# Stage heads: first dense tiles loaded in the mixing stage, and one attention area for both batches

## The diff under test

In the mixing stage SyncE waits for the first stores of o, then loads the first two tiles of o (`oin` now stands beside the early weights); `wb` moves to the dense block. In the dense block the transposes of tile 0 stand ahead of the one-column matmuls of the bias, the high and low cut of tile 0 ahead of that of `wa`, and the wait for the rows behind the first normalisation. Both batches share one set of attention tiles, with `q` and `t` among them. The first batch's query pass cuts a ninth block, the second batch's first tokens, into `q_hi[:, 0]` and `q_lo[:, 0]`, and then loads the second batch's two weights into `q`. The attention blocks end without the wait for the last store; the gates stage waits for it at its fifth turn.

```diff
                 early.load_weights(sp)
+                for s in range(2):
+                    sp.wait_ge(o_out[s], 32)
+                for s in range(2):
+                    early.load_o(sp, s)
                 clear_used(sp)
...
-        self.wb = ph.sb("wb", [P, F1 // P, D])
+        self.oin = ph.sb("oin", [P, 2, U, D])
...
+    def load_o(self, sp, i):
+        ox = self.o_d.rearrange("b n (y x) d -> (b n) x y d", x=2)
+        for c in range(2):
+            sp.dma_start(self.oin[c * N:(c + 1) * N, i % 2], ox[i * self.U:(i + 1) * self.U, c].rearrange("u y d -> y u d")).then_inc(self.o_in[i % 2], 16)
...
                 def load(i):
-                    reach(sp, o_turned, i - 1)
                     reach(sp, added1, i - 1)
-                    for c in range(2):
-                        sp.dma_start(oin[c * N:(c + 1) * N, i % 2], ...).then_inc(in_[i % 2], 16)
+                    if i >= 2:
+                        sp.wait_ge(o_turned, i - 1)
+                        early.load_o(sp, i)
                     sp.dma_start(xres[:, i % 2], ...).then_inc(in_[i % 2], 16)
                 load(0)
                 for dst, n in rows:
                     sp.dma_start(dst[:, :], early.rows[n]).then_inc(rows_in, 16)
                 load(1)
+                sp.dma_start(wb[:, :, :], k_rows(early.w2)).then_inc(wb_in, 16)
...
             # TensorE
                 pe.wait_ge(early.w_in, 16 * len(early.loads))
-                for f in range(MT):
-                    for k in range(KT):
-                        mm = pe.matmul(ps_m[:, f, 0:1], wa[:, k, f * P:(f + 1) * P], b1nc[:, k:k + 1], ...)
-                mm.then_inc(b1_turned, 1)
...
                 turn_o(0)
+                for f in range(MT):
+                    for k in range(KT):
+                        mm = pe.matmul(ps_m[:, f, 0:1], wa[:, k, f * P:(f + 1) * P], b1nc[:, k:k + 1], ...)
+                mm.then_inc(b1_turned, 1)
...
             # VectorE
-                for j, (lo, full, hi) in enumerate(((wo_lo, wo, wo_hi), (wa_lo, wa, wa_hi))):
-                    dve.wait_ge(w_hi_cut, j + 1)
-                    nc.vector.tensor_tensor(lo, full, hi, ALU.subtract).then_inc(w_cut, 1)
-                dve.wait_ge(b1_turned, 1)
-                nc.vector.tensor_tensor(b1s[:, :], ps_m[:, :, 0], b1c[:, :], ALU.add).then_inc(b1_made, 1)
-                dve.wait_ge(rows_in, 16 * len(rows))
-                nc.vector.tensor_tensor(hbr[:, :], b1nr[:, :], b2r[:, :], ALU.add).then_inc(hbr_made, 1)
+                dve.wait_ge(w_hi_cut, 1)
+                nc.vector.tensor_tensor(wo_lo, wo, wo_hi, ALU.subtract).then_inc(w_cut, 1)
...
                 keep_oT_lo(0)
+                dve.wait_ge(w_hi_cut, 2)
+                nc.vector.tensor_tensor(wa_lo, wa, wa_hi, ALU.subtract).then_inc(w_cut, 1)
+                dve.wait_ge(b1_turned, 1)
+                nc.vector.tensor_tensor(b1s[:, :], ps_m[:, :, 0], b1c[:, :], ALU.add).then_inc(b1_made, 1)
...
                         normalise(H_LN, i, hn[:, i % 2], h0[:, i % 2])
+                    if i == 0:
+                        dve.wait_ge(rows_in, 16 * len(rows))
+                        nc.vector.tensor_tensor(hbr[:, :], b1nr[:, :], b2r[:, :], ALU.add).then_inc(hbr_made, 1)
...
+class SecondKeyWeights:
+        self.mt, self.wv = (shared.q[:, j, :].rearrange("p (k d) -> p k d", k=KT) for j in range(2))
+        self.gb, self.kb0, self.bvr = shared.small[:, 0:KT], shared.small[:, 2 * KT:2 * KT + 1], shared.bvr
+    def cut_hi(self, act):
+        act.wait_ge(self.shared.w_in, 32)
+        self.nc.scalar.copy(self.mt_hi[:, :, :], self.mt).then_inc(self.mt_hi_cut, 1)
+        self.nc.scalar.copy(self.wv_hi[:, :, 0:D], self.wv).then_inc(self.wv_hi_cut, 1)
+        self.nc.scalar.copy(self.wv_hi[:, :, D:D + 2], self.shared.ends[:, :, :]).then_inc(self.wv_hi_cut, 1)
...
         # keys and values, SyncE
                     if b > 0:
-                        keys.load_tokens(sp, xlT_d, b * T, 0)
-                        keys.load_folded(sp)
-                        keys.load_values(sp)
                         keys.load_tokens(sp, xlT_d, b * T, 1)
                     for n in range(2, NBLK):
-                        sp.wait_ge(x_cut, n - 1)
+                        reach(sp, x_cut, n - 1 - FIRST)        # FIRST = 0 if b == 0 else 1
                         keys.load_tokens(sp, xlT_d, b * T, n)
                     clear_used(sp)
-                    sp.wait_ge(keys.ident_in, 16)
...
         # queries, SyncE
+                    if b == 0 and n == NBLK - 1:
+                        sp.wait_ge(q_cut, BLOCKS - 2)          # BLOCKS = NBLK + 1 - b
+                        for j, src in enumerate((FOLDED["mt"], k_rows(wvT))):
+                            sp.dma_start(q[:, j, :].rearrange("p (k d) -> p k d", k=KT), src).then_inc(shared.w_in, 16)
                     sp.wait_ge(added, (n + 1) * KB)
                     sp.dma_start(t2_d[b, rows, :].rearrange("(u p) d -> p u d", p=P), t[:, :, :]).then_inc(t2_out, 16)
                 clear_used(sp)
-                sp.wait_ge(t2_out, 16 * NBLK)
...
         # gates, SyncE
                     if i == 4:
+                        sp.wait_ge(FOLDED["area"].t2_out, B * (T // 512) * 16)
                         early.load(sp)
```

More of the change, by code:

```diff
@@ L772, in open @@
         self.w_in = ph.sem("w_in")
+        self.o_in = [ph.sem(f"o_in{s}") for s in range(2)]
+        self.w2 = w2
         def col(v):
@@ L1001, in _ @@
                 pe.wait_ge(early.w_in, 16 * len(early.loads))
-                for f in range(MT):
-                    for k in range(KT):
-                        mm = pe.matmul(ps_m[:, f, 0:1], wa[:, k, f * P:(f + 1) * P], b1nc[:, k:k + 1], start=(k == 0), stop=(k == KT - 1))
-                mm.then_inc(b1_turned, 1)
                 def turn_o(i):
-                    pe.wait_ge(in_[i % 2], (i // 2 + 1) * 48)
+                    pe.wait_ge(o_in[i % 2], (i // 2 + 1) * 32)
                     reach(pe, oT_kept, i)
@@ L1040, in _ @@
                 turn_o(0)
+                for f in range(MT):
+                    for k in range(KT):
+                        mm = pe.matmul(ps_m[:, f, 0:1], wa[:, k, f * P:(f + 1) * P], b1nc[:, k:k + 1], start=(k == 0), stop=(k == KT - 1))
+                mm.then_inc(b1_turned, 1)
                 for i in range(LAST + 1):
@@ L1065, in _ @@
                         pe.wait_ge(mT_made, n * 2 + 2)
+                        pe.wait_ge(wb_in, 16)
                         reach(pe, added3, n)
@@ L1107, in _ @@
                 keep_oT_hi(0)
+                nc.scalar.copy(wa_hi[:, :, :], wa[:, :, :]).then_inc(w_hi_cut, 1)
                 for i in range(LAST + 1):
@@ L1264, in _, with __init__ @@
                         nc.gpsimd.tensor_tensor(hb[:, i % 4], hg[:, i % 2], both(hbr), ALU.add).then_inc(hb_made, 1)
+class AttentionArea:
+    def __init__(self, nc, stack):
+        ph = Phase(nc, stack, "at", side="right")
+        n_keys, vw = T // P, D + 2
+        self.ident = ph.sb("ident", [P, P])
+        self.k_hi, self.k_lo = (ph.sb(n, [P, KT, T], F32R) for n in ("k_hi", "k_lo"))
+        self.v_hi, self.v_lo = (ph.sb(n, [P, n_keys, vw], F32R) for n in ("v_hi", "v_lo"))
+        self.q_hi, self.q_lo = (ph.sb(n, [P, 2, KT, 512], F32R) for n in ("q_hi", "q_lo"))
+        self.kb = ph.sb("kb", [P, n_keys])
+        self.q = ph.sb("q", [P, KT, 512])
+        self.t = ph.sb("t", [P, 4, D])
+        self.small = ph.sb("small", [P, 2 * KT + 1])
+        self.ends = ph.sb("wv_ends", [P, KT, 2])
+        self.bvr = ph.sb("bvr", [P, D])
+        self.t2_out, self.w_in = ph.sem("t2_out"), ph.sem("w_in")
@@ new lines, with __init__, load_tokens, cut_lo @@
+class SecondKeyWeights:
+    def __init__(self, nc, stack, shared):
+        ph = Phase(nc, stack, "kw1")
+        self.nc, self.shared = nc, shared
+        self.mt, self.wv = (shared.q[:, j, :].rearrange("p (k d) -> p k d", k=KT) for j in range(2))
+        self.gb, self.kb0, self.bvr = shared.small[:, 0:KT], shared.small[:, 2 * KT:2 * KT + 1], shared.bvr
+        self.mt_hi, self.mt_lo = (ph.sb(n, [P, KT, D], F32R) for n in ("mt_hi", "mt_lo"))
+        self.wv_hi, self.wv_lo = (ph.sb(n, [P, KT, D + 2], F32R) for n in ("wv_hi", "wv_lo"))
+        self.xs = ph.sb("xs", [P, 2, KT, 512])
+        self.x_in = [ph.sem(f"x_in{s}") for s in range(2)]
+        self.mt_hi_cut, self.mt_cut, self.wv_hi_cut, self.wv_cut = (ph.sem(n) for n in "mt_hi_cut mt_cut wv_hi_cut wv_cut".split())
+    def load_tokens(self, sp, xlT_d, t0, n):
+        sp.dma_start(self.xs[:, n % 2], xlT_d[:, :, t0 + n * 512:t0 + (n + 1) * 512].rearrange("k p t -> p k t")).then_inc(self.x_in[n % 2], 16)
+    def cut_hi(self, act):
[3 more added lines that the diff above has]
+        self.nc.scalar.copy(self.wv_hi[:, :, D:D + 2], self.shared.ends[:, :, :]).then_inc(self.wv_hi_cut, 1)
+    def cut_lo(self, dve):
+        dve.wait_ge(self.mt_hi_cut, 1)
```

(191 more changed lines are left out.)

396 lines of the change are left out of this document (196 added, 200 removed).

## What the kernel has to compute

```python
o = o.reshape(b, n, n, D) @ W_out
h = layer_norm(x + o, ln_agg_g, ln_agg_b)
m = relu(h @ W1 + b1) @ W2 + b2
x = layer_norm(m + h, ln2_g, ln2_b)
t = tokens(x)
q, k, v = (ln(t) @ W.T + bias for each of Wq, Wk, Wv)      # 4096 x 256 in each batch
t = t + softmax(q @ k.T / 16) @ v
# behind it: a recurrent layer over the 4096 tokens, with three gates
```

## Where the time went without the edit

| what | value |
|---|---|
| median of 3 runs | 3816.36 us (3816.0 to 3819.65) |
| profiled execution, own time | 3818.34 us |
| its span | 3816.5 us |
| mean granted TensorE clock | 0.978 |
| PE busy | 3493.4 us (92%) |
| DVE busy | 2918.6 us (76%) |
| ACT busy | 2444.4 us (64%) |
| POOL busy | 1309.3 us (34%) |

### Profiler output for the unedited kernel

The page is one execution under the profiler, slowest core; times in us unless marked ns, Lnnn a source line. Parts: engine busy times, 40 slices in busy tenths (PEclk is TensorE's granted clock), DMA queues, the critical chain, the costliest instruction groups (busy, mean ns, idle before and its releaser), DMA issues. The chain is left out here.

```text
span 3816.5 us, 81795 instructions
## 1 busy us (share of the span) xinstructions
PE 3493.4 (92%) x30707; PEld 2953.6 (77%) x30707; DVE 2918.6 (76%) x4371; ACT 2444.4 (64%) x6220; POOL 1309.3 (34%) x735
## 2 busy tenths in 40 slices
PE   8878888888879988999999989999999979899987
PEld 7755555555559977888888878888888878788886
DVE  4679999999968865777777766777777767677887
ACT  4548888888855545666666655666666633677775
POOL 0009999999955541000000001000000024222254
PEclk9989999999989989999999999999999989999999
DMA  5674111211124321000000010000000046555575
GB/s 147 196 207 108 44 39 44 64 41 44 39 69 135 118 93 46 18 18 17 18 18 12 12 53 17 18 18 17 18 18 12 12 153 211 170 144 143 143 227 166
DMA packets 199348, 294.39 MB, mean 77 GB/s; under 512 B 17920, under 2 KB 155520, under 8 KB 195968
## 3 DMA queue, kind: packets, MB, share of 16 engines
q1 hardware_dynamic: 189824, 282.08, 24.7%
q10 hardware_dynamic: 9216, 8.39, 0.6%
HBM read 197.87 MB, written 92.54 MB: 76 GB/s over the span
## 5 line engine op out<-in xcount | busy, mean ns | idle before, releaser
L737 POOL TENSOR_TENSOR mx_big<-mp_lvs,mx_big 128x1280 f32<-128x1280 f32 (+1 forms) x224 | 709.9, 3239 | 282.3 <-ACT mp_lvs L657 277.5
L712 DVE TENSOR_TENSOR mx_big<-mp_psL,mx_big 128x2816 f32<-128x2816 f32 (+1 forms) x224 | 691.4, 3145 | 21.2 <-PE mp_psO L602 18.3
L664 ACT ACTIVATE mp_cut<-mp_psO,mx_mask 128x128 f32<-128x128 f32 x2048 | 553.1, 405 | 140.1 <-PE mp_psO L602 110.2
L602 PE MATMUL mp_psO<-mx_big,mp_pair 128*16 128x256 f32 x8192 | 498.5, 383 | 110.8 <-DVE mx_big L712 84.9
L1538 PE MATMUL sv_psO<-at_v_hi,sv_p_hi 128*128 128x258 f32 x2048 | 584.0, 285 | 13.5 <-DVE sv_p_lo L1626 10.3
L1557 ACT ACTIVATE sv_S<-sv_psS,at_kb 128x512 f32<-128x512 f32 x512 | 353.0, 689 | 372.1 <-PE sv_psS L1512 294.3
L1538 PE MATMUL sv_psO<-at_v_lo,sv_p_hi 128*128 128x258 f32 x2048 | 578.6, 282 | 0.0
L1538 PE MATMUL sv_psO<-at_v_hi,sv_p_lo 128*128 128x258 f32 x2048 | 577.7, 282 | 0.0
L1601 DVE TENSOR_TENSOR sv_run<-sv_run,sv_S 128x512 f32<-128x512 f32 x448 | 313.3, 699 | 289.2 <-ACT sv_S L1557 289.2
L602 PEld LDWEIGHTS mp_psO<-mx_big,mp_pair 128*16 128x16 f32 x8192 | 324.7, 127 | 249.2 <-DVE mx_big L712 136.9
L1538 PEld LDWEIGHTS sv_psO<-at_v_hi,sv_p_hi 128*128 128x128 f32 x2048 | 386.2, 189 | 43.1 <-DVE sv_p_lo L1626 21.1
(11 more groups left out here) (288 smaller groups left out, 7724.1 us busy)
## 6 DMA issues: line engine op xcount, KB each, us to landing
re_xg<-xg SPq DMA_DIRECT2D x192, 384.0 KB, 3.3
xg<-ga_xg SPq DMA_DIRECT2D x32, 768.0 KB, 4.0
att<-mx_big SPq DMA_DIRECT2D x16, 1024.0 KB, 6.7
mp_pair<-att SPq DMA_DIRECT2D x128, 128.0 KB, 2.9
mx_big<-rv SPq DMA_DIRECT2D x14, 1024.0 KB, 11.9
fr_xr<-in_x SPq DMA_DIRECT2D x16, 512.0 KB, 4.7
fr_xl<-in_x SPq DMA_DIRECT2D x32, 256.0 KB, 4.2
rv<-fr_rvs SPq DMA_DIRECT2D x16, 512.0 KB, 3.2
```

What stands on the lines that cost most here:

```text
L602: mm = pe.matmul(psO[32 * j:32 * j + 2 * H, c % 2, q, :], pair[:, s, :, :, c * YC + y], Z[:, c % 2, y, :], start=True, stop=True, tile_pos ...
L664: ins = nc.scalar.activation(cut[:, s, c, :, h * DK:(h + 1) * DK], psO[:, c % 2, :, h * DK:(h + 1) * DK], ACT.Copy, scale=mask[:, h:h + 1])
L712: nc.vector.tensor_tensor(Z[:, c % 2, 0:m], psL[:, s, 0:D].unsqueeze(1).broadcast_to([P, m, D]), rv_place(big, seventh, b, c)[:, 0:m], ALU ...
L737: nc.gpsimd.tensor_tensor(Z[:, c % 2, m:YC], lvs[:, s, :].unsqueeze(1).broadcast_to([P, YC - m, D]), rv_place(big, seventh, b, c)[:, m:YC] ...
```

## On the chip

Change in run time: -0.41%.

| what | before | after |
|---|---|---|
| median | 3816.18 us (6 runs, 3813.91 to 3819.65) | 3800.75 us (6 runs, 3797.3 to 3806.51) |
| ratio to before | | 0.9959, 95% interval 0.9947 to 0.9972 |
| profiled execution, own time | 3818.34 us | 3802.11 us |
| its span | 3816.5 us | 3800.3 us |

The change makes the kernel 15.4 us (0.40%) faster. The page itself hardly moves: 92% of the span on TensorE in both, every other share within one point. The difference has to be read seam by seam, a seam being the place where the block of one stage ends and the next begins.

What follows compares the result with a forecast made beforehand. The prediction placed the savings at three seams where every compute engine idles, with what paces the stages untouched. Gains 7.2 + 7.8 + 1.6 = 16.6 us, added work nothing to 0.5 us, gave 3800 us, range 3795 to 3807.

Steps and rivals of the forecast that it cites:

- three gains: Savings at the dense head, second batch's head and gates head: 7.2 + 7.8 + 1.6 = 16.6 us.
- added work: One more GpSimd cut and three small DVE copies, in idle time, costing nothing to 0.5 us.
- Dense head: Dense block's start: tile already there, rows' wait behind the first normalisation; first sum at 1105.1 instead of 1112.35, gain 7.2 us.
- The step that named what paces it next: Dense head: TensorE's order sets the pace, four transposes then 16 one-column matmuls, 1097.6 to about 1102.3, then products.
- Second batch's head: Second batch's attention start: 2 us after the store's issue, then the weight's cut, 1.4 us; matmuls near 2253.6, gain 7.8 us.
- The second block of tokens: Second batch's head: loaded at the block's start, needs about 6 us to be cut, hidden behind the first block's matmuls.
- Gates head: Gates block's start: store to first load falls from 3.30 us to 1.7, gain 1.6 us.
- The way to the other side: Attention loop: 512 steps each 50 ns longer, 25.6 us, giving 3825 us; slower by over 0.2% had chance 0.04.

Runs made afterwards that it cites:

- the dense part alone: Kernel before plus only the first o tiles loaded in mixing and the new order at the dense head; 3809.24 us, ratio 0.9979.
- the attention part alone: Kernel before plus only the shared attention area, early second-batch tokens and weights, and no last-store wait at a query block's end; 3809.53 us, ratio 0.9981.
- the eight traces: Profiles of the kernel before (3816.18 us), the changed kernel (3800.75 us) and six follow-up kernels with parts alone or pieces of the change undone or moved.
- the four with the same dense code: Changed kernel, dense part alone, store's wait put back, and late cut; dense stage's last stretch 25.76, 27.18, 25.76 and 27.19 us.

## Review

### Why the prediction was right, and where it missed

The prediction summed three gains to 16.6 us, set the added work at nothing to 0.5 us, and gave 3800 us; measured were 15.4 us and 3800.75 us. That the time fits better than the gain is luck: two terms were off, by 0.6 and 0.7 us, and the median before moved by 0.2 us with more runs, inside runs of the changed kernel that lie up to 9.2 us apart. The main cause of the gain is that three blocks no longer begin with waits that work of the block before could cover, and the two parts of the change, run apart, show it: with the dense part alone the kernel took 3809.24 us, with the attention part alone 3809.53, against 3817.69 before, that is 8.45 and 8.16 us.

- **Dense head, forecast 7.2 us.** Measured 7.4: the first sum stands 7.29 us after the block's first instruction instead of 14.73. The step that named what paces it next was right too: transposes and one-column matmuls on TensorE ran from 1097.29 to about 1101.6 and the products right behind them. With the wait for the five broadcast rows put back in front, the first sum stood at 13.84 us, and with the tiles loaded late again at 11.25 us. Both halves of this part were needed, which the prediction priced as one term.
- **Second batch's head, forecast 7.8 us.** Measured 7.2. The mechanism was right and one size was off: for semaphore clears and barrier behind the store 2 us were allowed, and it took 2.47. Its own terms, the store's issue at 2250.34 plus 2 plus 1.4 for the cut of the weight, put the first matmul at 2253.74 and the gain at 7.7, not at 2253.6 and 7.8. That cut took 1.42 us. With the wait for the last store of t2 put back, 1.1 of the 7.2 us went; the other 6.1 are the tokens and weights fetched early. The second block of tokens was cut 6.7 us after the block's start, while TensorE was busy with the first until 8.6 us after it, so it stayed hidden. The stores of t2 landed a median of 2.9 us after their issue, which is what the block's end had to wait out. The Trainium skill, DMA: Bandwidth & Descriptors, Anatomy of one DMA — SWDGE (gpsimd) path, puts most of a transfer's fixed cost in the confirmation that the last byte has landed. These stores were issued by SyncE, not by GpSimd, and no run here shows how their 2.9 us divide.
- **Gates head, forecast 1.6 us.** Measured 1.62: store to first load 1.68 us instead of 3.30.
- **Added work, forecast nothing to 0.5 us, "in idle time".** This step failed. GpSimd was idle, but its added cut (the second batch's first tokens into a high and a low part, between the sixth and the seventh store of the first batch's result) was not free: it took place beside VectorE's running maximum, just where TensorE waits for the maximum that VectorE is making. The maximum of two short columns took 0.80 us instead of 0.16, the running maximum 0.96 instead of 0.69, and the interval between the two stores grew from 93.55 to 94.25 us. With the cut six steps of the attention loop later both operations and the interval were back at the values of before. The slowing was not gone, it had moved: a subtraction of VectorE there took 2.30 us instead of 0.69, and the slack around it covered that. The Trainium skill, SBUF — State Buffer, Who interferes with whom, has the rule: a VectorE instruction with two inputs in SBUF contends with a GpSimd instruction that reads SBUF. The trace agrees to the instruction: the slowed operations have both inputs in SBUF, the short one ends at 2113.86 where GpSimd's subtraction ends at 2113.83, and the reduction ahead of it, which reads PSUM, took 0.69 us with and without. In the run with the late cut, an operation of 128x512 with one input in PSUM took 0.67 us beside the same GpSimd subtraction that stretched the one with both inputs in SBUF to 2.30.
- **The way to the other side**, 50 ns more for each of the 512 attention steps from moved tiles (25.6 us), did not come: batch 0's query blocks took 765.21 us instead of 764.42, 0.7 us of it the cut, and batch 1's 763.66 instead of 763.59.

With the measured terms the sum is 7.4 + 7.2 + 1.6 - 0.7 = 15.5 us, beside 15.4 of the medians. The two profiled executions differ by 16.2 us. The 0.7 us more are a balance of steps that are in no term: 0.5 us by which the dense block began earlier, 0.7 us among its tiles and 1.8 us at its end, where TensorE's clock came back from 1.2 to 2.4 GHz in the middle of the fold of the two weights in one execution and behind it in the other; against them 0.5 us lost in the keys and values of batch 0, where the first products stood 0.43 us apart for seven of them before and for ten after the change, and 0.23 us apart from there on, again the two levels of the clock; and 0.6 us in the stages from there through batch 1 and 1.2 us in gates and recurrence, whose causes were not followed. The stretch at the dense stage's end spreads over 3.5 us in the eight traces, and over 1.4 us in the four with the same dense code.

### What to carry to other kernels

When a block's head waits for two things side by side, take both away: with the tile loaded early but the rows still waited for in front, 0.9 us were won; with the rows moved back but the tile loaded late, 2.0 to 3.5; with both, 7.4. A block needs to wait for its last store only where someone reads it, and the next barrier comes 1.1 to 1.6 us sooner without that wait. An idle engine's work is free only where the engine that it slows has slack: the same GpSimd cut cost 0.7 us beside the maximum that TensorE waited for, and nothing six steps later, though it stretched a VectorE subtraction there from 0.69 to 2.30 us.

### What the hardware showed that was not expected

A VectorE operation on 128x4 elements with both inputs in SBUF took 0.80 us instead of 0.16 and ended within 0.03 us of the GpSimd subtraction beside it. The kernel before makes such cuts too, twelve in a launch, and at each the same operation took 0.78 to 0.80 us; in the four query blocks without a cut beside it, it took 0.16. One of the twelve, and the block without a cut:

```profile
2026.65 2.70 POOL L1502 TENSOR_TENSOR at_q_lo<-sv_q,at_q_hi 128x1024 fp32r<-128x1024 f32 x1
...
2028.59 0.78 DVE L1614 TENSOR_TENSOR sv_top<-sv_top,sv_most 128x4 f32<-128x4 f32 x1
...
2122.55 0.16 DVE L1614 TENSOR_TENSOR sv_top<-sv_top,sv_most 128x4 f32<-128x4 f32 x1
```

Its intervals between stores are about 94.25 us with a cut and 93.55 without. 12 times 0.7 is some 8 us, an estimate of what moving all of them could give; only the cut that the change adds was moved.

The fold at the end of the dense stage ran longer or shorter with no change in its code, as the granted clock returned to 2.4 GHz within it or behind it: 5.8 us where its eight one-column matmuls took 1.03 us, 6.6 to 7.2 us where they took 1.85. In one trace of the eight the clock never fell there, and the fold took 4.1 us. The stage's last stretch lay between 24.08 and 27.58 us.
